# Adding gathered chunks over 26 to 56 columns instead of 64 in a graph network kernel

## The chip, the cores and the metric

The kernel runs on one core of one Trainium2 chip. The metric is the time of one launch in device microseconds (us); the time before is the median of three runs.

## The reference

A graph of 6250 nodes with 256 features each and 106,250 directed edges, sorted by their target (`dst`). Four layers follow one another, all of one form:

```
agg[i] = mean over the edges with dst == i of h[src]
y      = agg @ W_l.T + b + h @ W_r.T
```

Layer 0 takes `h = relu(layernorm(x) * gamma + beta)` and ends in `x1 = layernorm(x + y)`. Layers 1 to 3 start from x1, with relu behind layers 1 and 2; the output is `layernorm(x1 + y)` of layer 3. Every layer needs the whole result of the layer before, since an edge can come from any node.

## The kernel before, in words

Nodes are taken in 49 tiles of 128. Features are held as two fp16 parts (a high and a low one), so each product takes several matmuls.

The mean over the neighbours is made in two ways. For the first 30 target tiles (15 strips of 256 nodes), a dense count matrix is built in layer 0 by TensorE (`count`, ps_build, 196 columns a matmul, with hot_key and hot_lo from VectorE and a copy by ScalarE into a_sb), stored in DRAM (a_dram) and read back in layers 1 to 3, one strip of 3136 KB at a time. `aggregate` adds one source tile to a strip in each step: 4 matmuls of 256 columns into ps_agg. A strip takes 49 steps and a layer 735.

For the last 19 target tiles the edges are gathered. They are cut in 10 units (nine of two tiles, one of one tile) and 341 chunks of 128 edges (36 to a unit, 17 in the last). GpSimd (POOL) issues an indirect DMA for each chunk, which reads 128 rows of h_dram into one of MSG = 20 buffers of `msg`; it waits for the chunk 20 places back to be done, and at the start of a layer for all rows of the layer before to be stored (h_out). VectorE makes a 0/1 matrix hot_dst (edge by target place) for four chunks at a time. `add_chunk` on TensorE then adds the chunk: 4 matmuls (two halves of the features, two fp16 parts), each with the message as the loaded operand and hot_dst as the moving one, into 64 columns (CW) of the unit's 256 columns of ps_gather, from CHUNK_BASE on. Since the edges are sorted by target, a chunk holds only some 8 neighbouring targets, and the 64 columns leave room for where in the unit they fall.

The order on TensorE is written out by step: the projection of a finished tile if one is due (`project`, 12 matmuls of 256 columns), then the chunks of that step, then `aggregate`, and in layer 0 the counts. Chunks come every 2 steps in layer 0 (from step 6 on) and every 2.05 steps in layers 1 to 3 (from step 30 on). A wait in this order stops all that stands behind it.

Ahead of the layers, `find_windows` reads where the edges of each chunk begin, subtracts each chunk's base from its targets (chunk_dst), and counts the places that lie inside 0 to 63 (`inside`, `total`). If all edges are counted, the kernel takes the fast path described here; otherwise it takes a general path that handles 128 edges at a time with a strict chain of steps.

Of the kernel before, what the change touches and what calls it, by code (L numbers as in the profile page):

```python
# [9 lines left out]
P = 128  # L10
NODES = 6250
D = 256
EDGES = 106250
# [14 lines left out]
GP = 128  # L28
GC = -(-NG // GP)
GW = NS * SG // GP + 1  # L30
UNIT_TILES = [(i, i + 1) for i in range(DT, NT - 1, 2)] + [(NT - 1,)]
UNIT_CHUNKS = [36] * (len(UNIT_TILES) - 1) + [17]
UNIT_FIRST = [sum(UNIT_CHUNKS[:p]) for p in range(len(UNIT_TILES))]
NU = len(UNIT_TILES)
CH = sum(UNIT_CHUNKS)
CC = -(-CH // GP)
CW = 64
CHUNK_UNIT = [p for p in range(NU) for _ in range(UNIT_CHUNKS[p])]
CHUNK_BASE = [min(max((c - UNIT_FIRST[p]) * P * NODES // EDGES - CW // 2 + 4, 0), len(UNIT_TILES[p]) * P - CW)
              for c, p in enumerate(CHUNK_UNIT)]  # L40
PAST = (max(UNIT_CHUNKS) + 1) * P
KW = GD * NT
PT = 7
WL = 2 * KH * D
W_BATCH = 4
HB = 4
IN = 2
RING = 2
assert GP * GC >= NG and NT % PT == 0 and 2 * KW <= 512 and GW * GP >= NS * SG and DT % 2 == 0
# [1 line left out]
ALU = mybir.AluOpType  # L51
# [254 lines left out]
def find_windows(nc, mem, sh, feat, heads, edges, dst_rows, plan, vectors):  # L306
# [7 lines left out]
    heads_i = mem.sb("w_heads_i", [GP, ET], I32)  # L314
    heads_f = mem.sb("w_heads_f", [GP, ET])
    below = mem.sb("w_below", [GP, 2, ET])
    plan_t = mem.sb("w_plan", [GP, 3, GC + CC])
    row_f = mem.sb("w_row_f", [GP, GC + CC])
    row_i = mem.sb("w_row_i", [GP, GC + CC], I32)
    chunk_src = mem.sb("w_chunk_src", [GP, CC, P])  # L320
    chunk_dst = mem.sb("w_chunk_dst", [GP, CC, P])
    inside = mem.sb("w_inside", [GP, CC, P])
# [46 lines left out]
    with nc.Block() as block:  # L369
# [78 lines left out]
        def _(dve):  # L448
            steps = [0]

            def link(ins):
                steps[0] += 1
                ins.then_inc(v, 1)
                dve.wait_ge(v, steps[0])
# [40 lines left out]
            nc.vector.tensor_tensor(chunk_dst[:], pairs[:, :, :, 1], wide(plan_t[:, 2, GC:GC + CC], CC),  # L495
                                    ALU.subtract).then_inc(chunks_ready, 1)
            dve.wait_ge(chunks_ready, 1)
            link(nc.vector.tensor_scalar(inside[:], chunk_dst[:], float(CW), None, ALU.is_lt))
            link(nc.vector.scalar_tensor_tensor(out=inside[:], in0=chunk_dst[:], scalar=0.0, in1=inside[:],
                                                op0=ALU.is_ge, op1=ALU.mult))  # L500
            link(nc.vector.tensor_reduce(total[:, 1:2], inside[:].rearrange("p c e -> p (c e)"), AX_X, ALU.add))
# [326 lines left out]
HD = 4  # L828
NHB = -(-CH // HB)

# [84 lines left out]
for layer in range(LAYERS):  # L915
    for b in range(NHB):
        BATCHES_AT.setdefault(max(chunk_step(layer, b * HB) - HOT_LEAD, 0), []).append((layer, b))
assert all(chunk_step(layer, CH - 1) < (layer + 1) * LAYER_STEPS for layer in range(LAYERS))
# [14 lines left out]
class Fast:  # L933
# [70 lines left out]
    def tensor(self, pe):  # L1004
        nc, sh = self.nc, self.sh

        def count(s, g):

            n = s * SG + g
            batch = n // HB  # L1010
            if g % 2 == 0:
                wait(pe, self.a_built, n // 2 - 1)
            if g % HB == 0:
                pe.wait_ge(self.hot_done, 2 * batch + 2)
            nc.tensor.matmul(self.ps_build[:, g // 2 % 2, (g % 2) * KW:(g % 2 + 1) * KW],  # L1015
                             self.hot_lo[:, batch % RING, g % HB // IN, :, g % IN],
                             self.hot_key[:, batch % RING, g % HB // IN, :, g % IN],
                             start=True, stop=True).then_inc(self.counted, 1)

        def turn(job):  # L1020

            wait(pe, self.root_out, job.n)
            for k in range(KH):
                for part in range(2):
                    done = nc.tensor.matmul(self.ps_root[:, part, k, :],  # L1025
                                            self.hp[:, job.layer % 2, job.tile, part, k * P:(k + 1) * P],
                                            sh.ident16[:], start=True, stop=True)
            done.then_inc(self.turned, 1)

        def project(job):  # L1030
            if job.n % NT == 0:
                pe.wait_ge(self.w_in, 16 * (job.layer + 1))
            wait(pe, self.y_done, job.n)
            if job.unit is None:
                pe.wait_ge(self.sums_lo, job.strip + 1)
                sums = self.sums_t
            else:
                pe.wait_ge(self.gather_lo, job.unit + 1)
                sums = self.sums_g
            sums = sums[:, :, :, job.half * P:(job.half + 1) * P]  # L1040
            for side, own in enumerate((sums, self.root_t)):
                if side == 1:
                    pe.wait_ge(self.root_out, job.n + 1)
                for i, (part, w_part) in enumerate(PRODUCTS):
                    for k in range(KH):
                        done = nc.tensor.matmul(self.ps_proj[:, side, :], own[:, part, k, :],  # L1046
                                                self.w[:, job.layer % 2, w_part, side, k, :],
                                                start=(i == 0 and k == 0),
                                                stop=(i == len(PRODUCTS) - 1 and k == KH - 1))
            done.then_inc(self.proj_done, 1)  # L1050

        def add_chunk(layer, c):

            m, p = layer * CH + c, CHUNK_UNIT[c]
            unit, j = layer * NU + p, c - UNIT_FIRST[p]
            batch = layer * NHB + c // HB
            if j == 0:
                wait(pe, self.gather_lo, unit - 1)
            pe.wait_ge(self.dst_hot, batch + 1)
            pe.wait_ge(self.msg_in[m % MSG], 16 * (m // MSG + 1))  # L1060
            base = CHUNK_BASE[c]
            for k in range(KH):
                for part in range(2):
                    done = nc.tensor.matmul(  # L1064
                        self.ps_gather[:, unit % 2, k, base:base + CW],
                        self.msg[:, m % MSG, part * D + k * P:part * D + (k + 1) * P],
                        self.hot_dst[:, batch % HD, c % HB // IN, :, c % IN],
                        start=(j == 0 and k == 0 and part == 0), stop=(j == UNIT_CHUNKS[p] - 1 and part == 1),
                        skip_group_check=True)
            done.then_inc(self.chunk_done, 1)  # L1070

        def aggregate(q, h, tile):

            layer, b, slot = q // NS, q % 2, q % NS % 2
            if h == 0:
                wait(pe, self.sums_lo, q - 1)
                if layer == 0:
                    pe.wait_ge(self.a_built, (SG // 2) * (q + 1))
                else:
                    wait(pe, self.a_in[slot], 16 * loads_before(q))  # L1080
            if layer and q % NS == 0:
                pe.wait_ge(self.piece_done, FINISHED[layer - 1, tile])
            for k in range(KH):
                for part in range(2):
                    done = nc.tensor.matmul(  # L1085
                        self.ps_agg[:, b, k, :], self.hp[:, layer % 2, tile, part, k * P:(k + 1) * P],
                        self.a_sb[:, slot, tile, :], start=(h == 0 and k == 0 and part == 0),
                        stop=(h == NT - 1 and part == 1), skip_group_check=True)
            if h == NT - 1:
                done.then_inc(self.agg_done, 1)  # L1090

        for g in range(SG):
            count(0, g)
        for step in range(LAST_STEP):
            q, h = divmod(step, STRIP_STEPS)
            layer, s = divmod(q, NS)
            if job_at(step + TURN_LEAD):
                turn(job_at(step + TURN_LEAD))
            if job_at(step):
                project(job_at(step))  # L1100
            for at_layer, c in CHUNKS_AT[step]:
                add_chunk(at_layer, c)
            if layer < LAYERS:
                aggregate(q, h, tile_order(layer, s)[h])
            if q < NS - 1:
                for g in groups_at(h):
                    count(q + 1, g)
# [63 lines left out]
    def vector(self, dve):  # L1171
        nc, sh, vec = self.nc, self.sh, self.sh.vec
        steps = [0]

        def link(ins):
            steps[0] += 1
            ins.then_inc(self.prep, 1)
            dve.wait_ge(self.prep, steps[0])
# [13 lines left out]
        def hot_chunks(layer, b):  # L1192

            batch = layer * NHB + b
            if batch >= HD:
                before, b_before = divmod(batch - HD, NHB)
                dve.wait_ge(self.chunk_done, before * CH + min(CH, (b_before + 1) * HB))
            places = sh.chunk_dst[:, b * HB:(b + 1) * HB].rearrange("p (q g) -> p q g", g=IN)
            nc.vector.tensor_tensor(self.hot_dst[:, batch % HD],  # L1199
                                    sh.iota[:, 0:CW, :].unsqueeze(1).to_broadcast([P, HB // IN, CW, IN]),  # L1200
                                    places.unsqueeze(2).to_broadcast([P, HB // IN, CW, IN]),
                                    ALU.is_equal).then_inc(self.dst_hot, 1)

        def strip_rest(q):
# [275 lines left out]
```

## Time and profile before

| | us |
|---|---|
| median of 3 runs | 2122.5 (2120.72 to 2125.58) |
| time of the profiled execution | 2120.67 |
| its span | 2118.9 |

PE is TensorE's matmuls, PEld its weight loads, DVE VectorE, ACT ScalarE, POOL GpSimd and SP the queue of the plain DMAs. Matmuls are pipelined: one of them lasts longer than the distance between two starts, so the cost of a matmul in a full stream is the distance from start to start. The gathers are the lines L1166 (POOL), the matmuls of the chunks L1064, those of the strips L1085, of the projections L1046, of the counts L1015, and of the transposed root features L1025. In the profiled execution the chunks of layers 0, 1, 2 and 3 run from 214.9, 747.2, 1204.6 and 1664.3 us.

### The profile page before, as it was taken

The page shows a single profiled execution, that of the slowest core. Times are in us where ns is not written, and L with a number is a line of the kernel's source. Part 1 is how long each engine was busy: PE and PEld are TensorE (multiplying, and loading weights), DVE is VectorE, ACT ScalarE, POOL GpSimd, SP SyncE. Part 2 cuts the span into 40 slices and gives each one's busy share as a digit, 9 for nine tenths or more (in the row PEclk, how much of TensorE's full clock was granted, in tenths as well). Part 3 has the DMA queues.
Part 4 walks back from the last instruction along what each step waited for, and adds up shares of the span by engine and source line. Part 5 has one row for each costly group of instructions (what it writes and reads, how often), then busy time and mean ns, then how long its engine had stood idle before and what let it go on. Part 6 is the DMA issues. An engine that isn't in the chain of part 4 may idle for free.

```text
span 2118.9 us, 50610 instructions
## 1 busy us (share of the span) xinstructions
PE 1878.0 (89%) x21368; PEld 1680.3 (79%) x21368; DVE 924.9 (44%) x2430; ACT 466.9 (22%) x970; POOL 1357.3 (64%) x1406
## 2 busy tenths in 40 slices
PE   1013999999999989999999989999999899999997
PEld 1001999999999968898888879898898688889887
DVE  6885677777777512222222222222222233333334
ACT  3222555555555201000001000001000011111111
POOL 3403776767665077777777377777775477777773
PEclk8555999999999999999999999999999999999999
DMA  4523666666666256666665276566664466776673
GB/s 135 183 69 86 229 231 211 225 218 221 220 218 203 107 178 242 239 210 214 241 243 180 65 247 229 197 240 242 237 200 145 143 205 243 259 252 220 235 257 86
DMA packets 146319, 424.10 MB, mean 200 GB/s; under 512 B 37168, under 2 KB 93616, under 8 KB 138928
## 3 DMA queue, kind: packets, MB, share of 16 engines
q1 hardware_dynamic: 79344, 238.82, 30.5%
q0 software_dynamic: 66752, 182.02, 28.3%
q8 instruction: 175, 2.87, 0.6%
q14 instruction: 48, 0.39, 0.1%
HBM read 331.89 MB, written 88.83 MB: 199 GB/s over the span
## 4 chain that ended last, share of the span: by engine, by line
PE 72%; DMA 13%; POOL 3%; issue 2%; DVE 1%; ACT 1%; SPq 0%; DVEq 0%
PE f_ps_agg L1085 50%; DMA f_msg<-h_dram,chunk_src 12%; PE f_ps_proj L1046 9%; PE f_ps_gather L1064 7%; PE f_ps_build L1015 4%; POOL f_msg L1166 3%; PE f_ps_root L1025 2%; ACT f_a L1118 1%; DMA f_deg_dram<-deg 0%; DMA h_dram<-hp 0%; DMA f_deg_n<-f_deg_dram 0%; DVE f_y L1238 0%; DVE f_y L1232 0%; DVE f_y L1245 0%; DVE f_res L1262 0%
## 5 line engine op out<-in xcount | busy, mean ns | idle before, releaser
L1166 POOL DMA_INDIRECT f_msg<-h_dram,chunk_src x1364 | 1315.3, 964 | 674.6 <-issue 345.5
L1085 PE MATMUL f_ps_agg<-f_a,hp 128*128 128x256 f16 x11760 | 1544.2, 273 | 0.6 <-ACT f_a L1118 0.6
L1085 PEld LDWEIGHTS f_ps_agg<-f_a,hp 128*128 128x128 f16 x11760 | 1051.8, 98 | 101.3 <-ACT f_a L1118 1.0
L1064 PE MATMUL f_ps_gather<-f_hot_dst,f_msg 128*128 128x64 f16 x5456 | 385.7, 193 | 47.7 <-DMA f_msg<-h_dram,chunk_src 45.0
L1064 PEld LDWEIGHTS f_ps_gather<-f_hot_dst,f_msg 128*128 128x128 f16 x5456 | 337.1, 97 | 86.9 <-issue 56.1
L1232 DVE SCALAR_TENSOR_TENSOR f_y<-f_ps_proj,f_c_sum,vec 128x256 f32<-128x256 f32 x196 | 94.6, 483 | 600.1 <-PE f_ps_proj L1046 599.3
L1118 ACT ACTIVATE f_a<-f_ps_build 128x392 f16<-128x392 f32 x480 | 237.1, 497 | 259.1 <-PE f_ps_build L1015 248.0
L1148 ACT ACTIVATE f_root_t<-f_ps_root 128x512 f16<-128x512 f32 x196 | 116.5, 595 | 548.7 <-PE f_ps_root L1025 529.3
L1015 PE MATMUL f_ps_build<-f_hot_key,f_hot_lo 128*128 128x196 f16 x960 | 197.5, 257 | 24.5 <-DVE f_hot_lo L1187 20.4
L1206 DVE SCALAR_TENSOR_TENSOR f_sums_t<-f_ps_agg,f_sums_t 128x512 f16<-128x512 f32 x60 | 41.5, 692 | 284.9 <-ACT f_sums_t L1125 284.9
L1046 PE MATMUL f_ps_proj<-f_w,f_root_t 128*128 128x256 f16 x1176 | 160.4, 273 | 0.0
L1187 DVE TENSOR_TENSOR f_hot_key<-iota,key_t 128x784 f16<-128x784 f16 x240 | 134.2, 559 | 59.6 <-PE f_ps_build L1015 59.1
L1125 ACT ACTIVATE f_sums_t<-f_ps_agg 128x512 f16<-128x512 f32 x60 | 35.8, 597 | 511.3 <-PE f_ps_agg L1085 511.3
L1015 PEld LDWEIGHTS f_ps_build<-f_hot_key,f_hot_lo 128*128 128x128 f16 x960 | 92.2, 99 | 48.3 <-DVE f_hot_lo L1187 19.7
L1046 PEld LDWEIGHTS f_ps_proj<-f_w,f_root_t 128*128 128x128 f16 x1176 | 115.1, 98 | 13.3
L1187 DVE TENSOR_TENSOR f_hot_lo<-iota,lo_t 128x512 f16<-128x512 f16 x240 | 100.6, 419 | 0.0
L1046 PE MATMUL f_ps_proj<-f_w,f_sums_t 128*128 128x256 f16 x720 | 98.2, 272 | 2.5 <-DVE f_sums_t L1206 1.5
L1199 DVE TENSOR_TENSOR f_hot_dst<-iota,chunk_dst 128x256 f16<-128x256 f16 x344 | 94.6, 281 | 7.9 <-PE f_ps_gather L1064 7.9
L1238 DVE SCALAR_TENSOR_TENSOR f_y<-f_ps_proj,c_root,f_y 128x256 f32<-128x256 f32 x196 | 94.7, 483 | 6.2
L1046 PEld LDWEIGHTS f_ps_proj<-f_w,f_sums_t 128*128 128x128 f16 x720 | 70.0, 98 | 10.8 <-issue 1.8
L1025 PE MATMUL f_ps_root<-ident,hp 128*128 128x128 f16 x784 | 76.2, 220 | 0.0
L440 PE MATMUL w_ps<-ident,w_chunk_src 128*128 128x128 f32 x3 | 0.9, 439 | 77.6 <-DVE w_chunk_dst L495 77.6
(116 smaller groups left out, 784.1 us busy)
## 6 DMA issues: line engine op xcount, KB each, us to landing
f_a<-f_a_dram SPq DMA_DIRECT2D x39, 3136.0 KB, 12.2
f_a_dram<-f_a SPq DMA_DIRECT2D x15, 3136.0 KB
f_msg<-h_dram,chunk_src POOLq DMA_INDIRECT x1364
h_dram<-hp SPq DMA_DIRECT2D x147, 128.0 KB
hp<-in_x_dram SPq DMA_DIRECT2D x7, 896.0 KB, 5.6
h_dram<-hp SPq DMA_DIRECT2D x7, 896.0 KB
f_res<-in_x_dram SPq DMA_DIRECT2D x49, 128.0 KB
f_x_dram<-f_res SPq DMA_DIRECT2D x49, 128.0 KB
```

The source lines that it names most:

```text
L1015: nc.tensor.matmul(self.ps_build[:, g // 2 % 2, (g % 2) * KW:(g % 2 + 1) * KW], self.hot_lo[:, batch % RING, g % HB // IN, :, g % IN], sel ...
L1025: done = nc.tensor.matmul(self.ps_root[:, part, k, :], self.hp[:, job.layer % 2, job.tile, part, k * P:(k + 1) * P], sh.ident16[:], start= ...
L1046: done = nc.tensor.matmul(self.ps_proj[:, side, :], own[:, part, k, :], self.w[:, job.layer % 2, w_part, side, k, :], start=(i == 0 and k ...
L1064: done = nc.tensor.matmul(self.ps_gather[:, unit % 2, k, base:base + CW], self.msg[:, m % MSG, part * D + k * P:part * D + (k + 1) * P], s ...
L1085: done = nc.tensor.matmul(self.ps_agg[:, b, k, :], self.hp[:, layer % 2, tile, part, k * P:(k + 1) * P], self.a_sb[:, slot, tile, :], star ...
L1118: nc.scalar.activation(self.a_sb[:, s % 2, :, 2 * GD * j:2 * GD * (j + 1)], self.ps_build[:, j % 2, 0:2 * KW].rearrange("p (d h) -> p h d" ...
L1148: nc.scalar.activation(self.root_t[:], self.ps_root[:], ACT.Copy).then_inc(self.root_out, 1)
L1166: pool.indirect_dma_start(out=self.msg[:, m % MSG, :], out_offset=None, in_=self.h_dram[layer], in_offset=bass.IndirectOffsetOnAxis(ap=sh. ...
L1187: nc.vector.tensor_tensor(hot_t[:, batch % RING], sh.iota[:, 0:width, :].unsqueeze(1).to_broadcast([P, HB // IN, width, IN]), keys.unsquee ...
L1199: nc.vector.tensor_tensor(self.hot_dst[:, batch % HD], sh.iota[:, 0:CW, :].unsqueeze(1).to_broadcast([P, HB // IN, CW, IN]), places.unsque ...
L1232: nc.vector.scalar_tensor_tensor(out=y, in0=self.ps_proj[:, 0, :], scalar=self.c_sum[:, layer, i:i + 1], in1=vec[:, layer, :], op0=ALU.mul ...
L1238: nc.vector.scalar_tensor_tensor(out=y, in0=self.ps_proj[:, 1, :], scalar=self.c_root[:, layer:layer + 1], in1=y, op0=ALU.mult, op1=ALU.ad ...
```

## The change

Each batch of four chunks gets a width of its own, from the place of the chunk in its unit: targets early in a unit can lie off their expected place by less, as fewer edges have been drawn before them. The batches of a two-tile unit have the widths 26, 32, 36, 40, 42, 46, 48, 52 and 54; those of the last unit 26, 32 and then 56. The base is moved so that the width stands around the middle of the chunk's expected place. hot_dst is made, and the matmuls run, over that width alone. The number of instructions stays. The test in `find_windows` compares with a width for each chunk, which comes with the plan (four numbers for a column in place of three).

```diff
-CHUNK_BASE = [min(max((c - UNIT_FIRST[p]) * P * NODES // EDGES - CW // 2 + 4, 0), len(UNIT_TILES[p]) * P - CW)
-              for c, p in enumerate(CHUNK_UNIT)]
+def reach(c):
+
+    p = CHUNK_UNIT[c]
+    nodes = (c + 1 - UNIT_FIRST[p]) * P * NODES / EDGES
+    if p == NU - 1 and nodes > 80:
+        return 56
+    return min(2 * int(6 + 5.5 * (16 * nodes) ** 0.5 * NODES / EDGES), CW)
+
+
+HB = 4
+BATCH_WIDTH = [max(reach(c) for c in range(b * HB, min(CH, (b + 1) * HB))) for b in range(-(-CH // HB))]
+CHUNK_WIDTH = [BATCH_WIDTH[c // HB] for c in range(CH)]
+CHUNK_BASE = [min(max((2 * (c - UNIT_FIRST[p]) + 1) * P * NODES // EDGES // 2 - CHUNK_WIDTH[c] // 2, 0),
+                  len(UNIT_TILES[p]) * P - CHUNK_WIDTH[c]) for c, p in enumerate(CHUNK_UNIT)]
...
-            link(nc.vector.tensor_scalar(inside[:], chunk_dst[:], float(CW), None, ALU.is_lt))
+            link(nc.vector.tensor_tensor(inside[:], chunk_dst[:], wide(plan_t[:, 3, GC:GC + CC], CC), ALU.is_lt))
...
-                        self.ps_gather[:, unit % 2, k, base:base + CW],
+                        self.ps_gather[:, unit % 2, k, base:base + width],
                         self.msg[:, m % MSG, part * D + k * P:part * D + (k + 1) * P],
-                        self.hot_dst[:, batch % HD, c % HB // IN, :, c % IN],
+                        self.hot_dst[:, batch % HD, c % HB // IN, 0:width, c % IN],
...
-            nc.vector.tensor_tensor(self.hot_dst[:, batch % HD],
-                                    sh.iota[:, 0:CW, :].unsqueeze(1).to_broadcast([P, HB // IN, CW, IN]),
-                                    places.unsqueeze(2).to_broadcast([P, HB // IN, CW, IN]),
+            width = BATCH_WIDTH[b]
+            nc.vector.tensor_tensor(self.hot_dst[:, batch % HD, :, 0:width, :],
+                                    sh.iota[:, 0:width, :].unsqueeze(1).to_broadcast([P, HB // IN, width, IN]),
+                                    places.unsqueeze(2).to_broadcast([P, HB // IN, width, IN]),
                                     ALU.is_equal).then_inc(self.dst_hot, 1)
```

## Rows read from the trace of the kernel before

**Rows 1.** The page, part 4: the chain that ended last, by engine and line.
```profile
PE 72%; DMA 13%; POOL 3%; issue 2%; DVE 1%; ACT 1%; SPq 0%; DVEq 0%
PE f_ps_agg L1085 50%; DMA f_msg<-h_dram,chunk_src 12%; PE f_ps_proj L1046 9%; PE f_ps_gather L1064 7%; PE f_ps_build L1015 4%; POOL f_msg L1166 3%; PE f_ps_root L1025 2%; ACT f_a L1118 1%; DMA f_deg_dram<-deg 0%; DMA h_dram<-hp 0%; DMA f_deg_n<-f_deg_dram 0%; DVE f_y L1238 0%; DVE f_y L1232 0%; DVE f_y L1245 0%; DVE f_res L1262 0%
```

**Rows 2.** Windows, layer 0: stretch, its length, busy us by engine.
```profile
215.00:744.00 529.00, 527.22 (x6071) 481.41 (x6069) 377.25 (x1045) 266.03 (x569) 320.54 (x321) 1.00 0.62 206
```

**Rows 3.** Waits of PE in layers 0, 1, 2, 3: total us, times, longest.
```profile
PE f_ps_build L1015 <- DVE f_hot_lo L1187: 0.8, 2, 0.5
...
PE f_ps_gather L1064 <- DMA f_msg<-h_dram,chunk_src: 16.0, 13, 3.6
...
PE f_ps_gather L1064 <- DMA f_msg<-h_dram,chunk_src: 13.7, 10, 5.6
...
PE f_ps_gather L1064 <- DMA f_msg<-h_dram,chunk_src: 15.2, 11, 5.8
```

**Rows 4.** Timeline of PE at 1000 us: start, duration of the group, instructions.
```profile
1000.79 0.28 PE L1064 MATMUL f_ps_gather<-f_hot_dst,f_msg 128*128 128x64 f16 x4
1000.91 1.03 PE L1085 MATMUL f_ps_agg<-f_a,hp 128*128 128x256 f16 x8
1001.78 0.28 PE L1064 MATMUL f_ps_gather<-f_hot_dst,f_msg 128*128 128x64 f16 x4
```

**Rows 5.** Timeline of PE at 1006 and at 300 us: matmuls of 128 and 196 columns.
```profile
1006.63 0.39 PE L1025 MATMUL f_ps_root<-ident,hp 128*128 128x128 f16 x4
1006.85 0.60 PE L1085 MATMUL f_ps_agg<-f_a,hp 128*128 128x256 f16 x4
...
300.08 0.34 PE L1015 MATMUL f_ps_build<-f_hot_key,f_hot_lo 128*128 128x196 f16 x2
300.26 0.60 PE L1085 MATMUL f_ps_agg<-f_a,hp 128*128 128x256 f16 x4
```

**Rows 6.** Gathers on POOL, layers 0 to 3: duration ns, first and last start.
```profile
L1166 POOL DMA_INDIRECT f_msg<-h_dram,chunk_src x341: 940/947/1332, 175.1 to 674.0; - x171
L1166 POOL DMA_INDIRECT f_msg<-h_dram,chunk_src x341: 942/947/1167, 744.3 to 1172.5; - x171
L1166 POOL DMA_INDIRECT f_msg<-h_dram,chunk_src x341: 942/947/1176, 1201.8 to 1629.9; - x171
L1166 POOL DMA_INDIRECT f_msg<-h_dram,chunk_src x341: 942/947/1142, 1661.5 to 2088.3; - x171
```

**Rows 7.** Matmuls of the chunks, layers 0 and 1: first and last start.
```profile
L1064 PE MATMUL f_ps_gather<-f_hot_dst,f_msg x1364: 189/192/198, 214.9 to 702.5; 128*128 128x64 f16 x195
L1064 PE MATMUL f_ps_gather<-f_hot_dst,f_msg x1364: 189/192/262, 747.2 to 1180.8; 128*128 128x64 f16 x195
```

**Rows 8.** Chain that ended last, landings in layers 1, 2 and 3: start, us.
```profile
828.53 11.72 DMA f_msg<-h_dram,chunk_src
...
1128.51 10.55 DMA f_msg<-h_dram,chunk_src
...
1586.00 10.73 DMA f_msg<-h_dram,chunk_src
...
2045.68 10.84 DMA f_msg<-h_dram,chunk_src
```

**Rows 9.** Matmuls of the chunks behind layer 1's last late landing.
```profile
L1064 PE MATMUL f_ps_gather<-f_hot_dst,f_msg x144: 190/192/197, 1139.2 to 1180.8; 128*128 128x64 f16 x144
```

**Rows 10.** Timeline of PE: one wait in the middle of layer 1.
```profile
897.38 0.28 PE L1064 MATMUL f_ps_gather<-f_hot_dst,f_msg 128*128 128x64 f16 x4 [2.45 <-DMA f_msg<-h_dram,chunk_src]
```

**Rows 11.** Windows with granted clock (third figure from the end), layer 1.
```profile
769.00:776.00 7.00, 5.70 (x40) 4.30 (x39) 0.00 (x0) 0.60 (x1) 5.17 (x7) 0.52 0.84 283
...
894.00:901.00 7.00, 4.55 (x52) 3.91 (x49) 1.41 (x5) 0.00 (x0) 5.47 (x6) 1.00 0.75 273
```

**Rows 12.** Timeline of DVE ahead of the layers.
```profile
109.69 0.56 DVE L495 TENSOR_TENSOR w_chunk_dst<-w_window,w_plan 128x384 f32<-128x384 int32 x1
110.28 0.36 DVE L498 TENSOR_SCALAR w_inside<-w_chunk_dst 128x384 f32<-128x384 f32 x1
```

More of the change, by code:

```diff
@@ L45 @@
 W_BATCH = 4
-HB = 4
 IN = 2
@@ L316, in find_windows @@
     below = mem.sb("w_below", [GP, 2, ET])
-    plan_t = mem.sb("w_plan", [GP, 3, GC + CC])
+    plan_t = mem.sb("w_plan", [GP, 4, GC + CC])
     row_f = mem.sb("w_row_f", [GP, GC + CC])
@@ L1060, in add_chunk @@
             pe.wait_ge(self.msg_in[m % MSG], 16 * (m // MSG + 1))
-            base = CHUNK_BASE[c]
+            base, width = CHUNK_BASE[c], CHUNK_WIDTH[c]
             for k in range(KH):
@@ L1462 @@
     plan = np.stack([np.concatenate([groups, first]), np.concatenate([0 * groups, 2 * P * j]),
-                     np.concatenate([groups, base])]).reshape(3, GC + CC, GP).transpose(2, 0, 1)
+                     np.concatenate([groups, base]),
+                     np.concatenate([groups, np.array(CHUNK_WIDTH + [CW] * (CC * GP - CH))])]).reshape(4, GC + CC, GP).transpose(2, 0, 1)
     arrays = {
```

## The prediction

> **What bounds the kernel now.** I read the chain that ended last first. TensorE holds 72% of it, the landings of the gathered messages 12% and POOL's gathers 3% [rows 1]. So TensorE is not the limit everywhere, and the question is in which layers it is. A change that takes time from TensorE alone is worth something only there.
>
> I therefore took the windows and TensorE's waits layer by layer. In layer 0 TensorE is busy for 527.22 of 529 us [rows 2] and waits for others 0.8 us in all [rows 3]. VectorE works 377 us and ScalarE 266 us of that stretch, so both have room. POOL starts its 341 gathers at 175.1 to 674.0 us, one in 1.47 us [rows 6], which is more than the 1.26 us that it needs in the later layers: here the ring of 20 buffers holds it back, and TensorE sets the pace. Layer 0 is bound by TensorE.
>
> In layers 1 to 3 POOL starts a gather every (1172.5 - 744.3)/340 = 1.26 us, and it is 1.26 in layers 2 and 3 too [rows 6]. Each lasts 0.95 us with 0.3 us between two, whatever TensorE does. TensorE, where nothing stops it, needs less: behind the last late landing of layer 1 it runs 36 chunks (144 matmuls) from 1139.2 to 1180.8 us, that is 35 distances of 1.19 us, with all strips, projections and root features of that time in them [rows 9]. It wants 1.19 us a chunk and is given one in 1.26. The difference comes out as waits for messages, 16.0, 13.7 and 15.2 us in the three layers, and there are next to no others [rows 3]. The chain shows where: a message normally is there soon after its issue (the first gather of layer 1 starts at 744.3 and its matmul at 747.2 [rows 6, 7]), but when a strip of the count matrix is read at the same time it lands 10 to 12 us later. Seven such late landings stand on the chain in layer 1 between 828.53 and 1128.51 us, and others in layers 2 and 3 [rows 8]. From one to the next TensorE catches up on POOL, and at the next it waits. Whatever TensorE gains between two of them it loses at the second. Only what it gains behind the last one counts, since the layer's last tiles, their stores and the next layer's first gather follow from there.
>
> **The change, part by part.** *Columns.* The widths of the 341 chunks add up to 14,272 columns, against 341 x 64 = 21,824. Each chunk has 4 matmuls, so 4 x 7,552 = 30,208 columns less in a layer. The average width is 42.
>
> *What a column costs.* From start to start, eight matmuls of 256 columns take 1001.78 - 1000.91 = 0.87 us, 109 ns each, and four of 64 take 0.12 us, 30 ns each [rows 4]. Four of 128 take 0.22 us, 55 ns each [rows 5]. From 128 to 256 columns that is 0.42 ns a column, which is 2.4 GHz, the higher of the two levels; the line through them gives 28 ns at 64, so 64 columns still nearly lie on it. No row shows a narrower matmul. The bounds are therefore these. Upper: the line goes on, and a layer's matmuls get 30,208 / 2400 = 12.6 us shorter. Lower: 30 ns is what a matmul with its weight load costs at least, and nothing is saved. The row nearest to a value between is that of the counts: two matmuls of 196 columns take 0.18 us, 90 ns each [rows 5], 6 ns above the line. If a width that is not one of 64, 128 and 256 costs this on top, a chunk's matmul of 42 columns costs 19 + 6 = 25 ns, 5 less than now, and a layer of 1364 matmuls 6.8 us less. I take the middle of the bounds, half of the columns' time: 6.3 us a layer, which this row supports.
>
> Of the floor under a short matmul the rows show only that it is not above 30 ns. The Trainium skill (TensorE: Matmul & The Clock Gate, "Wait — 56ns, not 53.3ns?") states a distance from start to start that never falls below about 25 ns, however few the columns. No row here is that narrow; by it 64 columns have nearly reached the floor, the saving is 1364 x 4.5 ns = 6.1 us in layer 0 and 107 x 4 x 4.5 ns = 1.9 us behind the last landings, and the sum below would be 7.8 us in place of 7.7.
>
> *Layer 0.* It is bound by TensorE, so all of the 6.3 us moves the start of layer 1: layer 0 passes through `project`, stores and h_out to POOL, which waits there. Its bounds are 0 and 12.6 us. The next thing to come late would be VectorE or ScalarE with the counts, and they have a quarter of the stretch and more in hand [rows 2].
>
> *Layers 1 to 3.* POOL's 1.26 us stand. What counts is the work behind the last late landing: 36 chunks in layer 1 [rows 9], and as late in the other two layers, where the last ones start at 1586.00 and 2045.68 us [rows 8]. These chunks lose 64 columns less their widths, together 1.07 us at the full column price, so 0.5 us at half of it. Three layers: 1.6 us, bounds 0 and 3.2.
>
> *VectorE.* The masks hot_dst have fewer elements and the same number of instructions. VectorE bounds nothing in the layers, so that is worth nothing on the path. The base moves within the same bank, and no matmul is added.
>
> *Ahead of the layers.* One comparison with a scalar becomes one with a wide operand: 0.36 us becomes about the 0.56 us of the wide subtraction above it [rows 12]. VectorE's chain there is on the path to the first strip, so +0.2 us (bounds 0 and 0.3). The plan that is loaded grows by a third, from 24 to 32 KB, at the very start, beside larger loads.
>
> *Sum.* -6.3 - 1.6 + 0.2 = -7.7 us. The profiled execution took 2120.67 us (1.8 us above its span), so 2113.0 us for such an execution. The median of the runs is 1.8 us above it, so **2114.8 us** against 2122.5.
>
> **The rivals.** I call 0.2% (4.2 us) about what a measurement of this kernel can tell from no change; its three runs span 4.9 us.
>
> *The short matmul is already at its floor (chance 0.25).* 64 columns lie 2 ns above the line, which may be the first sign of a floor of 30 ns, or the weight load of 128 columns that each matmul brings with it cannot be repeated faster. Then only the 0.2 us remain: 2122.7 us. Against it: 2 ns are little, and the four share the cost of a semaphore update. The Trainium skill (TensorE: Matmul & The Clock Gate, "Back-to-back issue gap") gives one cost for all widths from 1 to 64, and by that table the matmuls would not get shorter at all. The row of 64 columns lies near the line rather than well above it, so the trace leaves this open.
>
> *The columns count in full (0.12).* Then -12.6 - 3.2 + 0.2 = -15.6 us, 2106.9 us.
>
> *TensorE's time counts in all layers (0.05).* If the late landings move with TensorE (the strips are read when TensorE is done with an earlier one), each layer gives its whole 6.3 us: 4 x 6.3 - 0.2 = 25 us, 2097.5 us. Against it stand POOL's 1.26 us, which are the same in all three layers, while a layer's 341 gathers at that pace already fill 428 of its 457 us.
>
> *Slower: widths off the grid are dear (0.06).* The counts' 196 columns cost 6 ns over the line. The surcharge that decides is about 11 ns: there 42 columns cost 30 ns as now. At three times the row's 6 ns, 42 columns cost 19 + 18 = 37 ns, 7 ns more than now, over 1364 matmuls of layer 0 and 107 x 4 behind the last landings: 9.5 + 3.0 + 0.2 = +12.7 us, 2135 us. Nothing in the rows points so high.
>
> *The clock.* It fell to half in layer 1 after the run of waits at its start (0.52 in 769:776), but not at a wait of 2.45 us in its middle (1.00 in 894:901) [rows 10, 11]. With TensorE faster, such waits grow by about 34 chunks x 4 x 4.6 ns = 0.6 us. If one of them let the clock drop there, most would still be made up before the next late landing; I count it in the tails.
>
> *The change does not do what it says (0.02).* If one edge fell outside its narrower window, the general path would run, many times slower. With the inputs' sorted targets, each of the 41,258 edges of the last 19 tiles lies inside the new windows, so I leave it a remainder.
>
> **How the numbers follow.** The forecast (part of the columns' time, in layer 0 and behind the last landings) has 0.50, and its own range is 2110 to 2119. 80% range: down to the full column price and a little (2106.0), up to the floor case with its scatter (2123.0). What is left out is the case of all layers, the slower one and the edges of the others. Faster by over 0.2%: 0.44 of the forecast's 0.50, the 0.12 and the 0.05, together 0.61. Slower: 0.07, the surcharge and a share of the remainder. The same: 0.32.
>
> **What would show it.** Right: four matmuls of a 42-column chunk start within about 0.10 us in place of 0.12; the chunks of layer 1 begin some 6 us earlier; POOL's 341 gathers still take 428 us in each later layer; TensorE's waits for messages grow by 5 us or more in each of them; the stretch from layer 1's first chunk to layer 2's stays near 457 us. Wrong: the distances stay at 0.12 us for all widths, or the later layers shrink by several us each, or POOL's pace changes.

## The result, and the profile after

The changed kernel takes 2109.73 us (median of 5 runs, 2107.17 to 2111.11) against 2121.06 us for the kernel before in the same comparison; the ratio is 0.9944, with a 95% interval of 0.9931 to 0.9958, so 9 to 15 us less. The forecast was 7.7 us less, 2114.8 us, in a range from 2106 to 2123; it lies a little short of the interval. The profiled execution has a span of 2106.6 us and took 2108.38 us.

The timeline of TensorE at 1001 us and at 745 us, and of the kernel with 16 columns (experiment 5 below), answers to [rows 4]: start, duration of the group, instructions.

```profile
1001.42 0.26 PE L1077 MATMUL f_ps_gather<-f_hot_dst,f_msg 128*128 128x46 f16 x4
1001.52 1.03 PE L1098 MATMUL f_ps_agg<-f_a,hp 128*128 128x256 f16 x8
...
745.19 0.25 PE L1077 MATMUL f_ps_gather<-f_hot_dst,f_msg 128*128 128x26 f16 x4
745.29 1.03 PE L1098 MATMUL f_ps_agg<-f_a,hp 128*128 128x256 f16 x8
```

```profile
1000.61 0.25 PE L1078 MATMUL f_ps_gather<-f_hot_dst,f_msg 128*128 128x16 f16 x4
1000.71 1.47 PE L1099 MATMUL f_ps_agg<-f_a,hp 128*128 128x256 f16 x12
```

Four matmuls take 0.10 us with 46 columns, with 26 and with 16: 26 ns each. Over all chunks, four take 119 ns at 64 columns, 103 at 26 to 48, 104 at 52 and 105 at 54. There is a floor of 26 ns, and 52 columns are all but on it. So a chunk saves some 15.6 ns, and the narrowing below 52 columns, nearly half of the columns taken away, gives TensorE nothing (0.3 ns a matmul).

The gathers on POOL and the matmuls of the chunks, layers 0 and 1, answer to [rows 6, 7] (duration ns, first and last start), and TensorE's waits in layer 1 to [rows 3].

```profile
L1179 POOL DMA_INDIRECT f_msg<-h_dram,chunk_src x341: 941/949/1679, 174.6 to 667.9; - x171
L1077 PE MATMUL f_ps_gather<-f_hot_dst,f_msg x1364: 173/182/192, 214.1 to 696.1; 128*128 128x26 f16 x23, 128*128 128x32 f16 x23, 128*128 128x40 f16 x21, 128*128 128x46 f16 x21
...
L1179 POOL DMA_INDIRECT f_msg<-h_dram,chunk_src x341: 942/947/1129, 737.8 to 1165.6; - x171
L1077 PE MATMUL f_ps_gather<-f_hot_dst,f_msg x1364: 173/182/237, 740.7 to 1172.6; 128*128 128x26 f16 x23, 128*128 128x32 f16 x23, 128*128 128x40 f16 x21, 128*128 128x46 f16 x21
...
  DMA f_msg<-h_dram,chunk_src: 16.4, 11
```

Layer 0's chunks run over 482.0 us instead of 487.6: 5.6 us less, against 341 x 15.6 ns = 5.3. In layer 1 POOL needs 427.8 us for its gathers, as before (428.2), and the chunks run over 431.9 us instead of 433.6. The waits of layer 1 are 16.4 us, where 16.0 stood before: they hardly grew, though each layer's matmuls got 5.3 us shorter. In layers 2 and 3 they are 15.9 and 18.0 us instead of 13.7 and 15.2. The granted clock tells where the rest is, in layer 1 at least. Windows of the changed kernel in layers 1 and 2 (third figure from the end), beside the windows of [rows 11]:

```profile
891.00:894.50 3.50, 3.50 (x22) 2.49 (x21) 0.00 (x0) 0.00 (x0) 2.82 (x3) 0.52 0.56 171
799.00:802.50 3.50, 3.50 (x21) 2.50 (x18) 0.00 (x0) 0.00 (x0) 2.59 (x4) 0.52 0.61 200
1345.00:1348.50 3.50, 3.31 (x23) 2.48 (x24) 0.00 (x0) 0.00 (x0) 2.60 (x3) 0.51 0.57 182
```

The clock fell to the 1.2 GHz level for about 3.4 us at 799 and 891 us in the middle of layer 1, and again in layer 2 at 1345 us. In the kernel before it was low only in the first 30 us of each later layer. Each such stretch takes some 1.7 us of work from TensorE. Two of them are 3.4 of the 5.3 us, and the layer's length less its waits bears this out: 431.9 - 16.4 = 415.5 us against 433.6 - 16.0 = 417.6, only 2.1 us less. TensorE had the slack for them here, since POOL sets the pace. Such falls are not the narrow matmuls' alone: with 64 columns in these layers the clock fell in the middle of one too, at 979.6 us in kernel 1 and at 801.4 and 1354.3 us in kernel 7 below.

One more place moved. The last store of layer 2, which POOL's first gather of layer 3 waits for, in the chain that ended last (start, us), the changed kernel first and the kernel before second:

```profile
1647.28 1.73 DMA h_dram<-hp
```

```profile
1657.49 3.75 DMA h_dram<-hp
```

It lands 2.0 us sooner. From the last chunk of layer 2 to the first of layer 3 it is 23.8 us instead of 25.9.

So the 12.3 us between the two profiled spans are 5.6 in layer 0, 3.4 in the chunks of layers 1 to 3, 2.1 at the end of layer 2, 0.8 ahead of the first chunk (214.1 us instead of 214.9; it lies between 213.0 and 215.7 us in the kernels below, so this is scatter) and 0.4 elsewhere. Of the 3.4 us, 1.7 are POOL's own gathers, from its first to its last, and 1.8 the distance at which TensorE ends a layer behind POOL.

### The profile page after: what moved, and what is told of

It reads as the page before. It is cut to its first block, busy times and chain, and to the rows that moved or that the text cites. A ratio compares the mean times of both kernels' runs of the same rounds, so it can differ in the third digit from the quotient of the medians.

```text
span 2106.6 us, 50610 instructions
## 1 busy us (share of the span) xinstructions
PE 1860.5 (88%) x21368; PEld 1654.0 (79%) x21368; DVE 908.9 (43%) x2430; ACT 466.5 (22%) x970; POOL 1358.5 (64%) x1406
## 4 chain that ended last, share of the span: by engine, by line
PE 72%; DMA 14%; POOL 2%; DVE 1%; issue 1%; ACT 1%; SPq 0%; DVEq 0%
PE f_ps_agg L1098 51%; DMA f_msg<-h_dram,chunk_src 13%; PE f_ps_proj L1059 10%; PE f_ps_gather L1077 6%; PE f_ps_build L1028 4%; POOL f_msg L1179 2%; PE f_ps_root L1038 2%; ACT f_a L1131 1%; DMA f_deg_dram<-deg 0%; DMA f_deg_n<-f_deg_dram 0%; DMA h_dram<-hp 0%; DVE f_y L1252 0%; DVE f_sums_t L1220 0%; DVE f_y L1246 0%; DVE f_hot_key L1200 0%
## 5 line engine op out<-in xcount | busy, mean ns | idle before, releaser
L1098 PEld LDWEIGHTS f_ps_agg<-f_a,hp 128*128 128x128 f16 x11760 | 1039.5, 97 | 106.3 <-ACT f_a L1131 1.0
L1077 PE MATMUL f_ps_gather<-f_hot_dst,f_msg 128*128 128x26 f16 (+8 forms) x5456 | 354.7, 182 | 52.5 <-DMA f_msg<-h_dram,chunk_src 50.3
L1077 PEld LDWEIGHTS f_ps_gather<-f_hot_dst,f_msg 128*128 128x128 f16 x5456 | 325.9, 97 | 93.3 <-issue 66.1
L1213 DVE TENSOR_TENSOR f_hot_dst<-iota,chunk_dst 128x104 f16<-128x104 f16 (+9 forms) x344 | 78.9, 235 | 8.0 <-PE f_ps_gather L1077 8.0
```

Source lines behind the costliest of these rows:

```text
L1077: done = nc.tensor.matmul(self.ps_gather[:, unit % 2, k, base:base + width], self.msg[:, m % MSG, part * D + k * P:part * D + (k + 1) * P] ...
L1098: done = nc.tensor.matmul(self.ps_agg[:, b, k, :], self.hp[:, layer % 2, tile, part, k * P:(k + 1) * P], self.a_sb[:, slot, tile, :], star ...
L1213: nc.vector.tensor_tensor(self.hot_dst[:, batch % HD, :, 0:width, :], sh.iota[:, 0:width, :].unsqueeze(1).to_broadcast([P, HB // IN, width ...
```

## The experiments

The kernels were timed in several sessions, each beside runs of the kernel before of its own, so two ratios are compared and not two times. The expectations speak of three theories: A, time on TensorE counts only where TensorE sets the pace; B, it counts in every layer alike; C, VectorE's shorter masks (hot_dst) help POOL in the later layers. The table gives the stretches from the profiles, in us: first to last chunk of layer 0, the same of layers 1 to 3 added up, and last chunk of layer 2 to first chunk of layer 3.

| kernel | ratio to before (95%) | layer 0 | layers 1 to 3 | end of layer 2 |
|---|---|---|---|---|
| before | 1 | 487.5 | 1300.3 | 25.9 |
| changed | 0.9944 (0.9931 to 0.9958) | 481.9 | 1296.9 | 23.8 |
| 1 narrow in layer 0 | 0.9966 (0.9952 to 0.9979) | 482.0 | 1299.9 | 23.8 |
| 2 narrow in layers 1 to 3 | 0.9976 (0.9966 to 0.9986) | 486.7 | 1297.2 | 23.9 |
| 3 full masks | 0.9966 (0.9954 to 0.9978) | 481.9 | 1301.0 | 24.1 |
| 4 96 columns | 1.0208 (1.0194 to 1.0222) | 504.2 | 1329.0 | 25.3 |
| 5 16 columns | one run, 2109.61 us | 481.6 | 1296.8 | 24.0 |
| 6 no width below 52 | 0.9963 (0.9949 to 0.9976) | 482.5 | 1299.0 | 23.9 |
| 7 masks twice | 1.0014 (1.0004 to 1.0024) | 487.5 | 1300.4 | 26.2 |
| 8 changed, again | 0.9954 (0.9941 to 0.9967) | 482.0 | 1303.0 | 23.8 |
| 9 narrow, split reads | 0.9901 (0.9887 to 0.9916) | 482.0 | 1286.1 | 23.8 |
| 9 again | 0.9894 (0.9876 to 0.9913) | 481.9 | 1289.1 | 23.7 |
| 10 64 columns, split reads | 0.9946 (0.9933 to 0.9959) | 487.6 | 1291.7 | 25.7 |
| 10 again | 0.9933 (0.9918 to 0.9948) | 487.5 | 1290.9 | 25.4 |

**1 and 2. One layer group at a time.** The widths are chosen by layer; shown for 1, and 2 has `layer == 0`.

```diff
             base, width = CHUNK_BASE[c], CHUNK_WIDTH[c]
+            if layer > 0:
+                width = min(CW, len(UNIT_TILES[p]) * P - base)
...
-            width = BATCH_WIDTH[b]
+            width = CW if layer > 0 else BATCH_WIDTH[b]
```

> The narrow widths in layer 0 alone; layers 1 to 3 make masks and matmuls 64 wide (fewer only where the unit ends), with the changed kernel's bases. A matmul of up to 52 columns starts 26 ns after the one before in the changed kernel's trace, one of 64 columns 29.7 ns, so four of them save 15.6 ns a chunk. Theory A, time counts only where TensorE sets the pace: 341 x 15.6 ns = 5.3 us in layer 0, so 5.3 us less than the kernel before (ratio 0.9975). Theory B, time counts in every layer alike: also 5.3 us here, and nearly all of the measured 12 us would then be missing, so it needs the next kernel. Theory C, the masks on VectorE or something else in the later layers gives what A lacks: 5 us here, and the rest of the measured 12 in the next.

> The narrow widths in layers 1 to 3 alone; layer 0 is 64 wide (fewer where the unit ends). Theory A: only the chunks behind each layer's last late landing count, 107 x 15.6 ns = 1.7 us less than before (0.9992). Theory B: 3 x 5.3 = 16 us less (0.9925). Theory C: about 6 us less (0.997), since the changed kernel was measured 12 us faster and layer 0 explains 5.3.

Narrow in layer 0 gives the whole 5.5 us there and a ratio of 0.9966, 7 us. Narrow in layers 1 to 3 gives 5 us (3 to 7 by the interval) in place of the 16 of theory B, which falls. The chunks of the three layers take 3.1 us less together, and the end of layer 2 another 2.0. That last gain is in both kernels, also where layers 1 to 3 are 64 wide, so it doesn't come from TensorE's time there.

**3. Full masks.** VectorE makes 64 columns, the matmuls stay narrow (`width = CW` in hot_chunks).

> The changed kernel with its masks made over all 64 columns again; the matmuls stay narrow. Theories A and B: VectorE is off the path, as fast as the changed kernel (0.9944 to the kernel before, within noise). Theory C, the shorter masks leave POOL or the memory more room: 3 us or more slower than the changed kernel (0.996 or above), and POOL's distance from gather to gather in layers 1 to 3 goes back from 1.256 to 1.259 us.

0.9966, 5 us above the changed kernel's first runs, but their repeat (8) has 0.9954. POOL's distance from gather to gather in layers 1 to 3 is 1.258 us on average, where the changed kernel has 1.256 the first time, as theory C wants; in the repeat, with masks as narrow, it is 1.260. By single comparisons theory C looked alive, so it got a test of its own (7).

**4. 96 columns** (`CW = 96` in the kernel before).

> The kernel before with 96 columns for every chunk in place of 64, masks too. 96 columns cost 96/2.4 + 2.5 = 42.5 ns, 13 more than 64 columns, so 52 ns more a chunk, 17.7 us in a layer. TensorE's own pace in layers 1 to 3 goes from 1.19 to 1.24 us a chunk, still below POOL's 1.26. Theory A: +17.7 us in layer 0 and 107 x 52 ns = +5.6 us behind the last late landings, +23 us (1.011), the waits for messages in each later layer shrinking from 15 us to a few. Theory B: 4 x 17.7 = +71 us (1.033).

It was 44 us slower, between both expectations. Layer 0 gave 16.7 us, near the 17.7 expected. Four matmuls now take 175 ns instead of 119, which would be 19 us, so some 2 us of it did not reach the layer's length; why is open. Layers 1 to 3 gave 28.7 us instead of 5.6. The gathers and the matmuls of layer 1, with TensorE's waits:

```profile
L1166 POOL DMA_INDIRECT f_msg<-h_dram,chunk_src x341: 942/947/1132, 759.1 to 1187.7; - x171
...
L1064 PE MATMUL f_ps_gather<-f_hot_dst,f_msg x1364: 203/205/282, 761.9 to 1204.1; 128*128 128x96 f16 x195
...
  DMA f_msg<-h_dram,chunk_src: 8.9, 4
```

POOL kept its pace (428.6 us), and TensorE ended 16.4 us behind it, with waits only at the layer's start. The 1.19 us a chunk that I had read from the layer's last 36 chunks [rows 9] is not TensorE's average: over layer 1 it is (433.6 - 16.0)/340 = 1.228 us. With 96 columns it is (442.2 - 8.9)/340 = 1.274, above POOL's 1.26, and TensorE becomes the limit. The two engines are 2.5% apart before, not 6%.

**5. 16 columns** in every matmul (`width = 16` and a base around the chunk's middle). This kernel leaves most edges of the gathered tiles out of the sums; it serves for the distances alone.

> The changed kernel with 16 columns in every matmul of the chunks; most edges of the gathered tiles are left out of the sums by this. Floor: the starts stay 26 ns apart, as at 26 to 52 columns, and layer 0's chunks take 482 us. No floor, but a price that steps with the width: under 26 ns and under 480 us.

The floor: 26 ns, and layer 0's chunks take 481.6 us, 0.3 less than in the changed kernel.

**6. No width below 52** (`max([52] + ...)` in BATCH_WIDTH).

> The changed kernel with no width below 52 (52, 54 and 56 columns), masks too. If TensorE's distance from start to start has a floor of 26 ns, which the changed kernel's trace shows for 26 to 52 columns alike, layer 0 is as long as in the changed kernel (chunks over 482 us against 487.5 before), and the time is that of the changed kernel plus at most the 1 to 2 us that somewhat wider masks cost by theory C: ratio to before 0.995. If the columns below 52 did count, half of the gain would go: 0.997 or more.

Layer 0 takes 482.5 us, as short as the changed kernel's within 0.6 us, and this decides it. The time does not: 0.9963 lies between the two expectations, and inside the interval of the changed kernel's repeat.

**7. Masks twice** in layers 1 to 3, on the kernel before.

```diff
                                     ALU.is_equal).then_inc(self.dst_hot, 1)
+            if layer:
+                nc.vector.tensor_tensor(self.spare[:, batch % 4],
+                                        sh.iota[:, 0:64, :].unsqueeze(1).to_broadcast([P, HB // IN, 64, IN]),
+                                        places.unsqueeze(2).to_broadcast([P, HB // IN, 64, IN]),
+                                        ALU.is_equal)
```

> The kernel before, with VectorE making each mask of layers 1 to 3 twice, the second time (as wide, 256 elements, about 0.28 us) into a spare buffer that nothing reads. Theory C, VectorE's masks hold up POOL's gathers: in the kernel before the 1023 gathers of layers 1 to 3 last 8.9 us longer in sum than 945 ns each, 6 us of it in those that run beside a mask, and with the narrow masks it is 7.1 us. Twice the masks should then add about 3 to 6 us to that and so to the time (ratio 1.0015 to 1.003), POOL's distance between gathers going from 1.258 to 1.261 to 1.264 us. Theory A, masks are off the path: no change (1.000).

POOL's gathers of layers 1 to 3 last 8.8 us beyond 945 ns each in sum, no more than the 8.9 before, and its pace is 1.259, 1.259 and 1.256 us in the three layers, where it was 1.259, 1.259 and 1.255. The layers' stretches are unchanged. The timed runs are 0.14% above before, 3 us, which no stretch of the profile places; theory C's range began at 0.15%. So the profile speaks against theory C and the timed runs do not: up to 3 us may hang on the masks.

**8. The changed kernel again.**

> The changed kernel once more, unaltered, beside new runs of the kernel before. Its first five runs were 12 us faster than before (ratio 0.9944), yet two kernels in which TensorE does the same came to 0.9966 (full masks) and 0.9963 (no width below 52). Theory A with scatter: what TensorE saves is worth 5.6 us in layer 0 and 2 to 3 us in the later ones, and this comes to 0.996 to 0.9965. Rival: narrow masks or narrow widths give 4 us more than those two kernels have, and this comes to 0.9945 again.

0.9954, 8.2 us by the medians, between both expectations. The profiled execution has 6.1 us more in layers 1 to 3 than the first one. 3.9 are a slower POOL (1.262 against 1.258 us a gather in layer 1), 2.2 a greater distance of TensorE behind it. Part of the latter is the clock: it fell to 1.2 GHz for 3.4 us at 2046.6 us, just where layer 3's last late landing ended. The 37 chunks behind that landing took 44.7 us, where 37 chunks at the end of layer 2 took 43.6 at 2.4 GHz. Single executions of one kernel differ by this much.

**9 and 10. Strips read in pieces.** The test of the late landings: each strip of the count matrix comes in 7 pieces, paced by the chunks, on the changed kernel (9) and on the kernel before (10).

```diff
+PARTS = 7
+PART_STEPS = 6
...
-            sp.dma_start(self.a_sb[:, slot].rearrange(strip_bytes), self.a_dram[strip_of(q)]
-                         ).then_inc(self.a_in[slot], 16)
+            n = NT // PARTS
+            sp.dma_start(self.a_sb[:, slot, part * n:(part + 1) * n].rearrange(strip_bytes),
+                         self.a_dram[strip_of(q)][:, part * n * SW:(part + 1) * n * SW]
+                         ).then_inc(self.a_in[slot], 16)
...
-            if h == 0 and NS <= q + 1 < LAYERS * NS and (q + 1) % NS >= 2:
-                load_a(q + 1)
+            if h % PART_STEPS == 0 and h // PART_STEPS < PARTS and NS <= q + 1 < LAYERS * NS and (q + 1) % NS >= 2:
+                if h:
+                    layer = q // NS
+                    sp.wait_ge(self.chunk_done, layer * CH + sum(chunk_step(layer, c) <= step for c in range(CH)))
+                load_a(q + 1, h // PART_STEPS)
```

> The changed kernel, with the read of each strip of the count matrix in layers 1 to 3 cut in 7 pieces of 448 KB that are issued 6 steps apart, each once the chunk of its step is done. In the changed kernel a message lands 10 to 12 us after its issue when a whole strip is read beside it, and TensorE ends a layer's chunks 7 to 9 us behind POOL's last gather. Theory A (POOL sets the pace, late landings set how far behind it TensorE runs): messages land within 4 us, TensorE ends 3 to 5 us behind POOL, so 3 to 4 us less in each of three layers, some 10 us less than the changed kernel (0.9895 to before). Rival: the gathers are slowed evenly by the reads instead, or TensorE's own work of 1.22 us a chunk is the limit and not the landings: no change against the changed kernel (0.9944).

> The kernel before (64 columns) with the strips of layers 1 to 3 read in 7 pieces. With the pieces alone the late landings go, so POOL alone limits TensorE in the later layers. Theory A: the 64 columns cost 5.3 to 5.6 us in layer 0 against the narrow kernel with split reads (ratio 0.9901), and next to nothing in the later layers, where TensorE's own 1.23 us a chunk stays below POOL's 1.256: about 6 us slower than it, 0.993. Theory B (columns count in every layer): 21 us slower than it, 1.000.

Layer 1 of the narrow kernel with split reads: gathers, matmuls and waits, then landings on the chain (start, us), and a window with the clock.

```profile
L1181 POOL DMA_INDIRECT f_msg<-h_dram,chunk_src x341: 942/946/1196, 738.5 to 1165.6; - x171
...
L1079 PE MATMUL f_ps_gather<-f_hot_dst,f_msg x1364: 173/182/232, 741.3 to 1170.0; 128*128 128x26 f16 x23, 128*128 128x32 f16 x23, 128*128 128x40 f16 x21, 128*128 128x46 f16 x21
...
  DMA f_msg<-h_dram,chunk_src: 16.6, 26
```

```profile
984.78 5.77 DMA f_msg<-h_dram,chunk_src
...
1139.22 5.04 DMA f_msg<-h_dram,chunk_src
```

```profile
780.00:1165.00 385.00, 374.14 (x4417) 332.88 (x4415) 97.69 (x267) 37.39 (x65) 291.77 (x307) 1.00 0.73 221
```

The landings on the chain take 4 to 6 us instead of 10 to 12 [rows 8]; I had expected all within 4. TensorE ends 4.4 us behind POOL instead of 8.3 before and 7.0 in the changed kernel. The clock stays at 2.4 GHz from 780 to 1165 us. The kernel takes 2098.56 us, 0.9901 of before: the fastest of all, and the only one of these edits that reaches layers 1 to 3 where they are bound. Here the shorter matmuls do turn into waits. With 64 columns and split reads TensorE's chunks of layer 1 run over 431.0 us with 13.8 of waits, which leaves 417.2 us of its own; narrow, it is 428.7 with 16.6, or 412.1. The 5.1 us of own time became 2.8 us of waits and 2.3 of time, and even these 2.3 are not TensorE's: POOL's own gathers of layer 1 run over 427.1 us here and over 429.3 in the 64-column kernel, and TensorE ends 4.4 and 4.6 us behind them.

That the clock stays up is not what gives the time. In the kernel before it was up from 776 us to the end of layer 1 as well, and there the split reads take the same 9 us from layers 1 to 3 (10 against before). What was not separated is the cutting of a read from its pacing: both are in this one edit.

Between 9 and 10 lie 9.5 us by their ratios, where I had expected 6. They had not been timed beside each other, so both ran once more, in one session.

> The narrow kernel with split reads once more. Its first runs were 9.5 us faster than the 64-column kernel with split reads, where 6 us had been expected; 5.6 us were layer 0, 1.9 us a store at the end of layer 2 that landed sooner, and 4 us of the rest POOL's own pace (1.256 against 1.260 us a gather). If that pace is scatter of single executions, this comes 7 to 8 us below its neighbour here and the paces change places or meet; if narrow masks or matmuls speed POOL up, it is again 9 to 10 us and 1.256.

> The 64-column kernel with split reads once more, beside the one above: 7 to 8 us slower than it if POOL's pace is scatter, 9 to 10 us and 1.260 us a gather if the widths set it. The end of layer 2 again takes some 2 us longer than in the narrow kernels in either case.

The second time it is 7.4 us by the medians and 8.3 by the ratios. The two profiled executions lie 9.2 us apart: 5.6 in layer 0, 1.8 in layers 1 to 3 and 1.7 at the end of layer 2. POOL's pace in layers 1 to 3 averages 1.256 us narrow and 1.259 wide this time, 1.256 and 1.260 the first time. So the two did not trade places, and in both pairs the gathers' excess over 945 ns is 7 us narrow and 10 us wide. But the changed kernel without split reads has 7 us once and 10 us the other time. And with the masks twice (7) it is no more than before. Whether the masks cost POOL 1 to 3 us in all stays open.

In 9's second execution TensorE ends layer 3 7.1 us behind POOL, not 4.4: again the clock fell, at 2050.2 us, where the layer's last landing of over 4 us ended.

## Why the prediction was right, and where it missed

**Where TensorE sets the pace.** Right. Layer 0 passed its gain on in full, in each of the kernels with narrow matmuls there (481.6 to 482.5 us), and kernel 1 shows it alone. The chunks of layer 1 begin 6.5 us earlier, where some 6 were forecast.

**What a matmul costs.** Here the size was near by luck. Half of the columns' time was taken, 6.3 us, against 5.6 measured, but that is not how the price runs: from 64 columns down to 52 a column gives back two thirds of its time (3.4 ns for 12 columns), below 52 nothing. At an average of 42 columns the two come out nearly alike, at 4.6 and 3.9 ns a matmul; with narrower widths they would have parted. The surcharge of the counts' 196 columns, which I used as support, does not apply: on the prediction's line 54 columns with it would cost 24 + 6 = 30 ns, and they cost 26.7. Narrow matmuls have a floor, at 26 ns. The Trainium skill (TensorE: Matmul & The Clock Gate, "Wait — 56ns, not 53.3ns?") puts this floor at about 25 ns; the trace agrees within a nanosecond, the matmuls here each bringing their weight load. The one cost for 1 to 64 columns in a table of the Trainium skill (TensorE: Matmul & The Clock Gate, "Back-to-back issue gap") does not hold here, as 64 cost 29.7 and 52 cost 26.

**Layers 1 to 3.** That POOL and the late landings hold these layers was right: theory B asked for 16 us in kernel 2, and its chunks gave 3.1. The forecast's term for the work behind the last late landing can be read directly: the same last 36 chunks of layer 2 took 41.6 us before and 41.0 in the changed kernel, the last 35 of layer 3 40.6 and 40.0, so 0.6 us a layer where 0.5 was forecast. In layer 1 the last late landing came sooner this time, with 59 chunks behind it instead of 36. In the layers' whole lengths the forecast 1.6 us can't be told from the scatter: over the six kernels with narrow matmuls there and whole reads the three stretches add up to 1296.8 to 1303.0 us, mean 1299.0 (kernels 2, 3, 5, 6, the changed one and its repeat), against 1299.9 to 1300.4 with 64 columns. Taking the late landings away took more from the same stretches, 9 us with 64 columns (kernel 10 against before) and 10 to 13 us with the narrow widths (kernel 9 against that mean).

**TensorE's own pace** was mis-sized: 1.19 us a chunk from the last 36, 1.228 over the layer. For a saving this changes little, for the 96 columns it decided.

**The waits.** This sign of being right failed. They were forecast to grow by 5 us or more in each later layer; they grew by 0.4, 2.2 and 2.8. In layer 1 the rest went into stretches at half the clock. I had left the clock in the tails, as it stayed up at one wait of 2.45 us [rows 10, 11]; it fell at others in the changed kernel. In the middle of a layer this costs nothing, as TensorE has slack there. Behind the last late landing it does: in the repeat (8), with full masks (3) and in the repeat of 9 it fell just there, and in 8 and 3 the last 37 chunks of layer 3 took 44.7 and 44.9 us, against 43.5 in kernel 2, where it stayed up. The profiled execution of the changed kernel's first runs has no such fall.

**What the sum lacked.** A store at the end of layer 2 that lands 2 us sooner. All kernels built on the kernel before (before, 4, 7, 10) have 25.3 to 26.2 us at this place and all built on the changed one 23.7 to 24.1, whatever their widths. It follows the program, not TensorE's time. The packets in the traces point at the cause. Near this store one packet of 16 KB of instructions is read (queue q8). In the kernel before it begins 1.0 us after the store was issued and takes 1.49 us, to 1660.00. Fifteen of the store's sixteen parts are through by 1658.8 us, and the packets of the last part come one by one behind it, to 1661.06. In the changed kernel it begins at 1648.57 us, when all sixteen parts are ending (1648.62). All five traces of kernels built on the one before show the first picture, all nine of the others the second. No run moved this read alone, so it stays an argument. With the store the account is 5.6 + 1.2 (the means above) + 2.0 = 9 us, against the 12 measured first (9 to 15) and 10 (7 to 13) in the repeat. That the forecast of 7.7 us lies so near is in part luck, since it had the columns too dear and the store not at all, and the two errors went opposite ways. The comparison ahead of the layers went from 0.36 to 0.56 us, as forecast.

**The rivals.** The full column price is out (16 columns cost 26 ns, not 9), and so is a floor at 30 ns. No narrow matmul was dearer. The case of all layers is out by kernel 2.

## What to carry to other kernels

Before shortening a matmul, look at the distance from start to start at the width it has: here 64 columns stood 4 ns above a floor of 26 ns, so there was little to take. Ask stage by stage which engine gives the pace, and take an engine's own pace over a whole stage (its length less its waits), not from its quickest stretch. Where a stage ends some way behind a producer, shorten that distance: cutting a large read into paced pieces gave some 10 us here, with no computation changed.

## What the runs showed of the hardware

- From start to start matmuls of 128 x 128 weights took 26 ns at 16 to 48 columns, 29.7 at 64 and 43.7 at 96, each with a weight load of its own, at 2.4 GHz.
- An indirect gather landed 2.7 us after the start of its issue with no large read beside it (the first of layer 3 in the kernel before, at 1661.50 us); with reads of 3136 KB the late ones on the chain took 10 to 12 us, with reads of 448 KB 4 to 6.
- TensorE's clock fell to 1.2 GHz for 3.4 us at a time in the middle of layers in which it had slack, in each execution with narrow matmuls and whole reads, but also in two kernels with 64 columns. With split reads its waits were more and shorter (26 in layer 1 in place of 11, for nearly the same time), and it stayed at 2.4 GHz from 780 to 1165 us; over layers 1 to 3 it was low for 0 to 7 us in the four executions with split reads, against 23 in the kernel before and 41 in the changed one.
- A store of 128 KB landed in 3.75 us with a 16 KB packet of instructions read during it, and in 1.73 us with that packet at its end.
